# First norm's chain on VectorE and an unbroken run of gathers; sparse attention sums rows of a product with the value matrix

**Trace summary.** How to read it: one execution, slowest core, us unless ns; L and a number is a source line. 1 busy time by engine, 2 the same in 40 slices (tenths; PEclk the granted TensorE clock), 3 DMA queues, 4 the chain that set the end, 5 groups by cost and what they waited for, 6 DMA issues and landing times. The chain is left out here.

```text
span 1735.0 us, 27853 instructions
## 1 busy us (share of the span) xinstructions
PE 1189.7 (69%) x7504; PEld 671.1 (39%) x7504; DVE 1276.9 (74%) x2194; ACT 729.9 (42%) x1766; POOL 583.4 (34%) x1029
## 2 busy tenths in 40 slices
PE   3204656477777699984789888559996999604860
PEld 3103444122222233322455555235554677503650
DVE  5387999688888799997888998479875786432442
ACT  1323233599999300000376768644443444101220
POOL 6341221633233000003366667554431222242016
PEclk6556777555555555557899999879998999756985
DMA  8800000111111111113222222050000000025965
GB/s 127 122 6 7 25 29 27 40 37 31 35 36 31 33 49 42 48 30 100 57 58 68 62 57 51 15 194 1 1 1 2 1 1 1 0 91 182 290 227 179
DMA packets 98387, 103.89 MB, mean 60 GB/s; under 512 B 13144, under 2 KB 94296, under 8 KB 98304
## 3 DMA queue, kind: packets, MB, share of 16 engines
q1 hardware_dynamic: 76240, 73.38, 15.1%
q0 software_dynamic: 4656, 12.72, 3.7%
q10 hardware_dynamic: 17408, 16.78, 3.0%
HBM read 68.10 MB, written 34.73 MB: 59 GB/s over the span
## 5 line engine op out<-in xcount | busy, mean ns | idle before, releaser
L873 DVE TENSOR_REDUCE neg_max<-PS 128x256 f32 (+3 forms) x512 | 385.7, 812 | 37.3 <-PE PS L794 35.1
L1319 DVE TENSOR_REDUCE m_q_max<-PS 128x4 f32<-128x512 f32 (+2 forms) x192 | 194.6, 1042 | 28.3 <-PE PS L1045 23.7
L906 ACT ACTIVATE PS<-PS,neg_max 128x384 f32<-128x384 f32 (+2 forms) x384 | 213.0, 559 | 4.0 <-DVE neg_max L873 0.6
L1290 ACT ACTIVATE m_probs<-PS 128x512 int8<-128x512 f32 (+1 forms) x352 | 175.3, 569 | 79.0 <-PE PS L1045 78.7
L1180 POOL CAST m_steps<-m_probs 128x2048 bf16<-128x2048 int8 (+3 forms) x128 | 165.7, 1321 | 116.3 <-ACT m_probs L1290 113.3
L790 PE MATMUL PS<-sa_qk 32*128 32x384 bf16 (+3 forms) x512 | 114.4, 443 | 71.4 <-ACT PS L906 63.0
L1038 PE MATMUL PS<-mq_other,mq_own 128*128 128x384 bf16 (+3 forms) x512 | 106.3, 312 | 49.4 <-DVE m_q_max L1319 38.4
L1038 PE MATMUL PS<-mk_other,mk_own 128*128 128x256 bf16 (+3 forms) x512 | 116.2, 303 | 10.1 <-ACT m_probs L1290 5.1
L790 PE MATMUL PS<-sb_qk 32*128 32x256 bf16 (+3 forms) x512 | 114.2, 443 | 7.9 <-DMA sb_qk<-KT 5.4
L918 POOL TENSOR_TENSOR sa_narrow<-sa_narrow 128x256 f32<-128x256 f32 (+2 forms) x192 | 69.2, 360 | 149.7 <-ACT sa_narrow L900 121.2
L794 PE MATMUL PS<-mask_k,ident 128*128 128x128 bf16 x512 | 101.2, 301 | 0.0
(11 more groups left out here) (422 smaller groups left out, 2667.6 us busy)
## 6 DMA issues: line engine op xcount, KB each, us to landing
e_w<-in_L_ffn_weights SPq DMA_DIRECT2D x64, 192.0 KB, 4.0
YS<-f_zero SPq DMA_DIRECT2D x16, 512.0 KB, 6.8
e_y<-YS ACTq DMA_DIRECT2D x32, 256.0 KB, 4.9
RS<-e_res ACTq DMA_DIRECT2D x32, 256.0 KB, 4.3
sa_qk<-QT SPq DMA_DIRECT2D x32, 128.0 KB, 2.0
sa_qk<-KT SPq DMA_DIRECT2D x32, 128.0 KB, 2.1
sb_qk<-QT SPq DMA_DIRECT2D x32, 128.0 KB, 2.0
sb_qk<-KT SPq DMA_DIRECT2D x32, 128.0 KB, 2.1
```

The source lines that it names most:

```text
L873: nc.vector.tensor_reduce(out[:, t, bass.ds(b * HG + hg, 1), h:h + 2].rearrange("p g h -> p (g h)"), g.PS[:, 2 * (u % SETS):2 * (u % SETS) ...
L906: last = nc.scalar.activation(bank, bank, ACT.Exp, bias=at(out), accum_out=at(sums))
L1290: nc.scalar.activation(key_tile(probs, h, t)[:, heads[0]:heads[-1] + 1], g.PS[:, WEIGHED + at % 3, 0:len(heads) * w].rearrange("p (n c) -> ...
L1319: v.tensor_reduce(out=q_max[:, half, t, hg * HG + heads[0]:hg * HG + heads[-1] + 1], in_=banks.rearrange("p b (n c) -> p b n c", c=w) if p ...
```

**Timings so far.**

| what | value |
|---|---|
| median of 3 runs | 1739.15 us |
| the profiled execution | 1736.72 us, span 1735.0 us |
| PE busy | 1189.7 us (69%) |
| DVE busy | 1276.9 us (74%) |
| ACT busy | 729.9 us (42%) |
| POOL busy | 583.4 us (34%) |
| granted TensorE clock, mean | 0.736 |
| X's normalising starts | 74.3 us |
| sparse attention, first instruction | 1315.1 us |

**Computes.**

```python
h = _L0_tok_ref(x, L0_tok_weights)                 # a row of a table for each token
h = h + _L0_attn_ref(_layernorm(h), ...)           # qkv = qmatmul(x, w_attn) + b_attn; 8-bit grids by column, then by row
h = h + _L0_ffn_ref(_layernorm(h), ...)
h = h + _L1_attn_ref(_layernorm(h), ...)
h = h + _L1_ffn_ref(_layernorm(h), ...)            # each token goes to the expert with the largest logit

def _L1_attn_ref(summaries, Wq, bq, Wk, bk, Wv, bv, Wo, bo):   # K = 8
    q = summaries @ Wq + bq; k = summaries @ Wk + bk; v = summaries @ Wv + bv
    scores = jnp.einsum('bnd,bmd->bnm', q, k) / math.sqrt(d_)   # causal
    topk_vals, topk_idx = jax.lax.top_k(scores, K)
    attn = jax.nn.softmax(sparse, axis=-1)                     # over the K kept scores
    out = jnp.einsum('bnm,bmd->bnd', attn, v)
    return out @ Wo + bo
```

**Modification.** The first norm's scales are computed on VectorE in two halves of four batches. GpSimd makes the pads first and then issues all 32 gathers in one run. ScalarE takes over the scaling of WA, the folded output bias is added after the rounding's loop, and the last two batches are rounded one by one. In sparse attention TensorE multiplies a batch's turned tokens by WVO first (`values`, into YV), and the probabilities sum rows of YV tile by tile (`weighted`); the copy of the sums and the second product are gone, adds and statistics go tile by tile, and the routing follows one step earlier. The calls of `first_scales` elsewhere pass GpSimd as before.

```diff
-        EARLY, PAIR = 6, 2
+        EARLY, PAIR = 4, 2
...
-        norm_chain = Chain(nc.gpsimd, ln_chain)
-
-        def scales(pool, lo, hi):
-            pool.wait_ge(counted, hi * TB)
-            first_scales(nc, pool, norm_chain, g, lo, 1, hi - lo, ln)
+        def scales(dve, lo, hi):
+            chain = Chain(dve, ln_chain)
+            chain.n = lo and 23
+            dve.wait_ge(counted, hi * TB)
+            first_scales(nc, dve, chain, g, lo, 1, hi - lo, ln, nc.vector)
             part = slice(lo * TB, hi * TB)
-            norm_chain.go(nc.gpsimd.tensor_tensor(offset[:, part], g.mean[:, part], g.rstd[:, part], ALU.mult))
-            norm_chain.wait()
-            nc.gpsimd.tensor_single_scalar(offset[:, part], offset[:, part], -1.0, ALU.mult).then_inc(scaled, 1)
+            chain.go(nc.vector.scalar_tensor_tensor(out=offset[:, part], in0=g.mean[:, part], scalar=-1.0, in1=g.rstd[:, part],
+                                                    op0=ALU.mult, op1=ALU.mult))
+            chain.wait()
+            assert chain.n == (lo and 23) + 23
+            dve.sem_inc(scaled, 1)
...
-            pool.wait_ge(rows_ready, 1)
-            gather(range(EARLY))
             st = Steps(pool, padded)
             for n, first in enumerate((3, 0)):
                 st.link(nc.gpsimd.memset(pads[:, n], 1.0))
...
                                                 base=-first, pattern=[[0, S]], channel_multiplier=1))
                 st.link(nc.gpsimd.affine_select(out=pads[:, n], in_=pads[:, n], compare_op=ALU.is_ge, fill=0.0,
                                                 base=first + 2, pattern=[[0, S]], channel_multiplier=-1))
-            scales(pool, 0, EARLY)
-            gather(range(EARLY, B))
+            pool.wait_ge(rows_ready, 1)
+            for t in range(T):
+                nc.gpsimd.indirect_dma_start(out=g.H[:, t, :], out_offset=None, in_=a["L0_tok_weights"],
+                                             in_offset=bass.IndirectOffsetOnAxis(ap=rows[:, t:t + 1], axis=0)
+                                             ).then_inc(gathered[t // TB], 16)
...
+            scales(dve, 0, EARLY)
+
+        add_bias = fold_weights(nc, g, [a["L1_attn_" + n] for n in ("Wq", "Wk", "Wv", "Wo")],
                      [a["L1_attn_" + n] for n in ("bq", "bk", "bv", "bo")], block, c)
-
-        @block.gpsimd
-        def _(pool):
-            scales(pool, EARLY, B)
-
         bias_rows(nc, g, a["L0_attn_b_attn"], block, c)
...
+            act.wait_ge(inv_ready, 1)
+            act.wait_ge(w_done, 2)
+            for e in range(EC):
+                nc.scalar.activation(g.WA[:, e], g.WA[:, e], ACT.Copy, scale=x_s1[:, e:e + 1])
...
-                if b == EARLY - 2:
-                    for late in range(EARLY, B):
-                        counts(dve, late)
+                if b == EARLY:
+                    scales(dve, EARLY, B)
                 dve.wait_ge(normed, b * TB + TB)
                 st.link(nc.vector.tensor_reduce((some if b else col)[:], by_column(b), AX, ALU.max, apply_absolute_value=True))
                 if b:
                     st.link(nc.vector.tensor_tensor(col[:], col[:], some[:], ALU.max))
+                if b < EARLY:
+                    counts(dve, b + EARLY)
...
-                st.link(nc.vector.tensor_scalar(g.WA[:, e], g.WA[:, e], x_s1[:, e:e + 1], None, ALU.mult))
...
-                    rounded(n - 1)
-            rounded(B // PAIR - 1)
+                    rounded((n - 1) * PAIR, n * PAIR)
+            add_bias(dve)
+            for b in range(B - PAIR, B):
+                rounded(b, b + 1)
...
-    @block.vector
-    def _(dve):
+    def add_bias(dve):
         dve.wait_ge(folded, 3)
         dve.wait_ge(b_in, 80)
         nc.vector.tensor_tensor(g.bo_fold[:], g.PS[:, 7, 0:E], bo[:], ALU.add)
+
+    return add_bias
...
-def first_scales(nc, pool, st, g, lo, batches_apart, count, tmp):
-
-
-    p = nc.gpsimd
+def first_scales(nc, eng, st, g, lo, batches_apart, count, tmp, p):
...
-        Y, yT, qT = sb("Y", [P, 3, TB, E]), sb("yT", [P, 2, EC, S]), sb("qT", [P, 2, EC, S])
+        Y, yT, qT = sb("Y", [P, 2, TB, E]), sb("yT", [P, 2, EC, S]), sb("qT", [P, 2, EC, S])
...
-        pT, avT = sb("pT", [P, TB, S]), sb("avT", [P, EC, S])
+        pT, YV = sb("pT", [P, TB, S]), sb("YV", [P, 2, TB, E])
...
-            def weighted(b, d):
-                pe.wait_ge(p_copied, b * TB + TB)
-                pe.wait_ge(q_ready, min(b + 2, B) * EC)
-                for k in range(TB):
-                    last = nc.tensor.matmul(g.PS[:, d, k * P:S], Y[:, b % 3, k, d * P:(d + 1) * P], pT[:, k, k * P:S],
-                                            start=(k == 0), stop=(k == TB - 1))
-                last.then_inc(av_done, 1)
-
-            def projected(b):
-                pe.wait_ge(av_ready, b * EC + EC)
-                if b > 1:
+            def values(b):
+                pe.wait_ge(q_ready, b * EC + EC)
+                for t in range(TB):
+                    for d in range(EC):
+                        last = nc.tensor.matmul(g.PS[:, t // 2, t % 2 * E:(t % 2 + 1) * E], yT[:, b % 2, d, t * P:(t + 1) * P],
+                                                WVO[:, d], start=(d == 0), stop=(d == EC - 1), skip_group_check=True)
+                    if t % 2:
+                        last.then_inc(v_done, 1)
+
+            def weighted(b, t):
+                n = b * TB + t
+                pe.wait_ge(p_copied, n + 1)
+                pe.wait_ge(v_ready, b * EC + EC)
+                if t < 2 and b > 1:
                     pe.wait_ge(l_read, b - 1)
-                for t in range(TB):
-                    n = b * TB + t
-                    if n > 1:
-                        pe.wait_ge(added, n - 1)
-                    for d in range(EC):
-                        last = nc.tensor.matmul(g.PS[:, 6 + t % 2, 0:E], avT[:, d, t * P:(t + 1) * P], WVO[:, d],
-                                                start=(d == 0), stop=(d == EC - 1))
-                    last.then_inc(o_done, 1)
+                if n > 1:
+                    pe.wait_ge(added, n - 1)
+                for k in range(t + 1):
+                    last = nc.tensor.matmul(g.PS[:, 6 + t % 2, 0:E], pT[:, k, t * P:(t + 1) * P], YV[:, b % 2, k],
+                                            start=(k == 0), stop=(k == t))
+                last.then_inc(o_done, 1)
...
             queries(0)
+            values(0)
             scores(0, 0)
             scores(0, 1)
             for s in range(B):
                 if s > 0:
-                    weighted(s - 1, 0)
+                    weighted(s - 1, 3)
                 scores(s, 2)
-                if s > 0:
-                    weighted(s - 1, 1)
-                if s > 2:
-                    turn_routed(s - 3)
+                if s > 1:
+                    turn_routed(s - 2)
                 turn_probs(s, 0)
                 if s + 1 < B:
                     turn(s + 1)
                 scores(s, 3)
-                if s > 2:
-                    logits(s - 3)
+                if s > 1:
+                    logits(s - 2)
                 turn_probs(s, 1)
                 if s + 1 < B:
                     queries(s + 1)
-                if s > 0:
-                    projected(s - 1)
+                weighted(s, 0)
+                weighted(s, 1)
                 turn_probs(s, 2)
                 if s + 1 < B:
+                    values(s + 1)
                     scores(s + 1, 0)
+                weighted(s, 2)
                 turn_probs(s, 3)
                 if s + 1 < B:
                     scores(s + 1, 1)
-            for d in range(EC):
-                weighted(B - 1, d)
-            turn_routed(B - 3)
-            logits(B - 3)
-            projected(B - 1)
-            turn_routed(B - 2)
-            logits(B - 2)
-            turn_routed(B - 1)
-            logits(B - 1)
+            weighted(B - 1, 3)
+            for b in range(B - 2, B):
+                turn_routed(b)
+                logits(b)
...
-            def copy_weighted(b, d):
-                act.wait_ge(av_done, b * EC + d + 1)
-                if b > 0:
-                    act.wait_ge(o_done, b * TB)
-                nc.scalar.activation(avT[:, d], g.PS[:, d, :], ACT.Copy).then_inc(av_ready, 1)
+            def copy_values(b):
+                for n in range(EC):
+                    act.wait_ge(v_done, b * EC + n + 1)
+                    if b > 1:
+                        act.wait_ge(o_done, (b - 1) * TB)
+                    nc.scalar.activation(YV[:, b % 2, 2 * n:2 * n + 2], g.PS[:, n, :].rearrange("p (t e) -> p t e", e=E), ACT.Copy
+                                         ).then_inc(v_ready, 1)
...
-            def inverse(b):
-                dve.wait_ge(p_ready, b * TB + TB)
-                nc.vector.reciprocal(rec[:, b % 2], total[:, b % 2]).then_inc(inverted, 1)
-
-            def add(b):
-                dve.wait_ge(biased, b + 1)
-                dve.wait_ge(inverted, b + 1)
```

(142 more changed lines are left out.)

**Predicted.** The prediction took ScalarE's late start in the first norm, behind GpSimd's gathers, and a TensorE busy in all of sparse attention's middle steps as the bounds. It summed 1739 - 6 - 1 = 1732 us, range 1720 to 1743.

**Effect.** The edit saved 0.71% of the run time.

The changed kernel takes 1725.58 us (median of 5 runs, 1722.14 to 1729.42) against 1739.37 us for the kernel before on the same chip. The ratio is 0.9929, with a 95% interval from 0.9909 to 0.9948: faster by 0.5 to 0.9%, 12.3 us by the ratio and 13.8 us by the medians. The profiled execution has a span of 1725.4 us, where the one before had 1735.0.

The account below looks back on a forecast made before the run.

Parts of the forecast that it names:

- The wait that the first norm lost: First norm: ScalarE could start at 56.8 us but starts at 74.3, behind bias copies waiting, through TensorE, for GpSimd's wide copy.
- The size without disturbance, -14: First norm: the gain in us if the early pad stores did not compete with the gathers.
- forecast 16: First norm: ScalarE starts normalising 16 us earlier, with gathers ending near 51 us and TensorE's products near 58.
- forecast 12: First norm: VectorE's column maxima end about 12 us earlier, as VectorE also has the second scale chain to do.
- forecast 1 to 2: First norm: moving WA's scaling (3.1 us) to ScalarE and cutting the last rounding give 1 to 2 us more.
- The size with disturbance, -6: First norm: the gain taken with pad stores competing with gathers, between -14 (little contention) and +2 (gathers held back).
- some 8 us later: First norm: the first gathered batch, for which VectorE waits amid the weight work, lands this much later beside the pad stores.
- the rows that the prediction read: DMA rows of the profile before: gathers landed after 6.7 us without the pad stores and after 16.6 us beside them.
- the second chain of scales: First norm: scale work that VectorE takes on besides the column maxima, an estimated 4.8 us.
- the term that was mis-sized: -1: Sparse attention: 1 us gained, between -4 and +4, with work moved from the drain into the fill.
- a price of 3.7 us: Sparse attention's fill: the first scores come 3.7 us later, behind the value products.
- The way to the other side: Pad stores starve the gathers: norm stage ends 3 us later, new attention waits add 3, 1745 us; slower had chance 0.16.

**Why the prediction met the first norm's size with a link missing, and was too small on sparse attention.**

The forecast was 1732 us, 7 us off 1739, with a range from 1720 to 1743; measured were 1725.6 us beside 1739.4, 12.3 us off by the ratio. The side and the range held, and the centre was 6 us too high.

**The main cause.** The gain has two halves: ScalarE began to normalise X 6.6 us earlier in the first norm, since the wide copy ahead of it no longer stood behind interrupted gathers (51.6 us for 66.8), and in sparse attention the last batch and what follows it took 17.5 us less, for 11.9 us more ahead of it. With the first norm's part of the change alone the stage behind it began 5.6 us earlier (135.9 us for 141.5) and the kernel took 0.9975 of the time. With sparse attention's part alone that part took 196.6 us for 202.2 and the kernel took 0.9968 of the time.

**The wait that the first norm lost.** I read that ScalarE's normalising waited behind copies of folded biases, which hung on a wide copy that GpSimd made behind its last gathers. That was so: the wide copy came at 51.6 us for 66.8, and normalising started at 67.7 for 74.3.

**The size without disturbance, -14.** With SyncE's stores of the pads (two of 2 MB) held back until the gathers had landed, the stage behind the first norm began at 127.5 us, 14.0 us earlier than before the change. The terms were near: normalising began 14.7 us earlier (forecast 16), the column maxima ended 11.7 us earlier (forecast 12), and the moved scaling of WA and the split last rounding gave 2.3 us (forecast 1 to 2).

**The size with disturbance, -6, met partly by luck.** The prediction said that the pad stores, now issued early, would compete with the gathers: the first batch would land some 8 us later, the folding of the matrices on TensorE would follow, and -14 would shrink to -6. The stage gained 5.9 us, and holding the stores back gave 8.1 us more. But the first batch was ready 13.6 us later than before (32.7 us for 19.1), and the rows that the prediction read gave 9.9 us (16.6 less 6.7) and not 8. ScalarE's copies of the folded biases came only 3.5 us later with the early stores than with the held ones (done at 63.2 us for 59.7). The other 4.5 us of the 8.1 are a wait that the prediction did not have, told next. GpSimd was not held at all: it issued all 32 gathers by 51.6 us. The gathers' landing went from 6.7 to 20.5 us, and the first store landed after 40.1 us, for 23.6 with no gathers beside it, so each stream slowed the other. By the Trainium skill, "DMA: Bandwidth & Descriptors", section "Queues, rings and completion order", each DMA engine takes turns between the queues that have work, a packet at a time. By that rule the gathers should go at some part of their pace and not stop, and the trace agrees: the first batch was ready at 32.7 us, while the first store landed only at 50.3 (10.2 + 40.1).

**A link that the prediction left out.** It priced the second chain of scales on VectorE (an estimated 4.8 us; it took 4.0) and said nothing of the first. In the changed kernel the first chain bounds ScalarE. The late first batch pushed it to 54.4 us, where it met GpSimd's work on the bias rows, and it took 13.3 us. With the bias work held until the chain was done it took 4.0 us, normalising began 4.4 us earlier, and the stage behind began 3.0 us earlier. The cost lies inside the 8.1 us of the pad stores and is not added to it: with the stores late the chain ran at 39 to 43 us, before the bias work began. By the Trainium skill, "SBUF — State Buffer", section "Who interferes with whom", VectorE and GpSimd share a pair of ports, and whichever issues first holds it for its whole instruction. The section says this of VectorE's operations with two inputs there, beside a GpSimd instruction that reads there, and of those in a two-port mode, which tensor_scalar can enter. The trace agrees: operations of both kinds took 0.17 us alone, and those that were held took up to 1.3 to 1.6 us beside GpSimd operations of 1.5 to 1.7 us.

**Sparse attention, the term that was mis-sized: -1, measured -5.6.** That TensorE is full in the middle steps and that the products cost the same was right (76.64 of 76.80 us busy, 3.62 us for the value products). Two readings behind the -1 were wrong:

- The first scores, which come later since the value products stand ahead of them, were booked as a price of 3.7 us. They are none. With the value products moved behind the first scores the first maximum came 3.8 us earlier and the stage took 196.5 us for 196.6. Where TensorE's work binds, what is moved from the drain ahead is paid for when TensorE does it and not a second time by those who wait. The part up to the last batch's first maximum grew by 11.9 us with 12.3 us more of TensorE's work, and the last batch from there up to its statistics shrank by 14.6 us. Of the 2.7 us between the two, 1.7 are idle time of TensorE (11.5 us before and 9.8 after, up to the last statistics) and 1.0 is less busy time; the granted clock in the last batch's part was 0.95 and is 1.00. This division is read from the two traces, and no run took it apart.
- The order on VectorE after the last statistics was not read at all. Before, the choice of experts of the batch before last stood ahead of the last normalising, and it waited for logits that TensorE makes there slowly (16 small products took 3.62 us, in a stretch with a mean granted clock of 0.58; the same took 1.87 us in the middle steps, at 1.00). In the changed kernel that choice begins before the last scales are ready, the normalising follows them by 0.4 us for 2.8, and the stretch shrank by 2.9 us. With only that order changed in the kernel before, the last normalising ahead of the choice, the stage shrank by 2.5 us.

**The way to the other side.** The prediction named a way to 1745 us, by a wide copy after 67 us and last batches after 85 us. Neither came: the wide copy came at 51.6 us, and VectorE took the last batch's statistics at 82.9 us without a wait.

What stays open: the stretches of unchanged code, between the first norm and sparse attention and behind it, differed by +1.3 and +0.6 us between the two profiled executions. They differ by as much among kernels that share them, so no cause in the change is claimed. How the remaining 2.7 us of sparse attention's gain divide is read and not tested, as said above.

**What to carry to other kernels.**

When an engine is full through the middle steps of a software pipeline, don't price the fill and the drain by who starts later. Count that engine's idle time and its time at the lower clock over the whole stage, and read the last steps' order on every engine, since a few microseconds stand there that no step in the middle shows. When work or stores move to an early idle time, look at what runs beside them on the DMA engines and on the ports of VectorE and GpSimd: here two stores with no hurry took 8.1 us of the 14.0 us by which the reordering could bring the next stage forward, and one wait gave them back.

**What was not expected of the hardware.**

- Operations of VectorE on 128x16 elements took mostly 0.17 us with GpSimd idle and up to 1.6 us beside GpSimd's operations on 128x768. A chain of 23 small operations took 4.0 us alone and 13.3 us so.
- GpSimd issued its gathers at the same 1.25 us each while the landings took 20.5 us (median) for 6.7. When the first batch's four tiles had landed, at 32.7 us, the 18th was being issued, and all 32 were by 51.6 us.
- The two streams slowed each other: 2 MB of pads landed in 40.1 us beside the gathers and in 23.6 us without them.
